# The residual rows gathered into the output buffer before the expert's result is added

## The edit

The residual rows are gathered plainly into `y_out`, before the expert's result of that slot is there, one slot ahead in GpSimd's order. VectorE then adds `o_ps` to them in place. Before, ScalarE copied `o_ps` to `y_out`, and a gather that adds in the DMA came after it. The store is the same. The semaphore `y_based` becomes one for each buffer.

```diff
+            def base_rows(j):
+                pool.wait_ge(token_made, j + 1)
+                wait(pool, y_stored, 16 * (j - 1))
+                nc.gpsimd.indirect_dma_start(out=y_out[j % 2][:], out_offset=None, in_=x2_dram[:, :],
+                                             in_offset=bass.IndirectOffsetOnAxis(ap=token_i[:, j:j + 1], axis=0)).then_inc(y_based[j % 2], 16)
+
             def finish_rows(j):
-                pool.wait_ge(token_made, j + 1)
                 pool.wait_ge(y_made, j + 2)
-                nc.gpsimd.indirect_dma_start(out=y_out[j % 2][:], out_offset=None, in_=x2_dram[:, :],
-                                             in_offset=bass.IndirectOffsetOnAxis(ap=token_i[:, j:j + 1], axis=0),
-                                             compute_op=ALU.add).then_inc(y_based, 16)
-                pool.wait_ge(y_based, 16 * (j + 1))
                 nc.gpsimd.indirect_dma_start(out=out.rearrange("b s h -> (b s) h"),
...
                 token_of_rows(j)
                 if j > 2:
                     finish_rows(j - 3)
-            for j in range(SLOTS - 3, SLOTS):
+                if j > 0:
+                    base_rows(j - 1)
+            finish_rows(SLOTS - 3)
+            base_rows(SLOTS - 1)
+            for j in range(SLOTS - 2, SLOTS):
                 finish_rows(j)
...
-            act.sem_inc(y_made, 1)
...
-            def out_y(j, p):
-                if isinstance(j, int) and j == SLOTS - 1:
-                    act.wait_ge(chunk_used, 3 * KC * SLOTS)
-                else:
-                    act.wait_ge(chunk_used, chunks_through(j + 1, 3 * KC - 1))
-                wait(act, y_stored, 16 * (j - 1))
-                nc.scalar.copy(y_out[p][:], o_ps[:]).then_inc(y_made, 1)
...
-                if not first:
-                    out_y(j - 1, 1 - p)
             steps(act, SLOTS, block)
             down_high(SLOTS, SLOTS - 1, place_of_slot(act, SLOTS - 1))
-            out_y(SLOTS - 1, (SLOTS - 1) % 2)
...
+            dve.sem_inc(y_made, 1)
+
+            def out_y(j, p):
+                dve.wait_ge(chunk_used, 3 * KC * SLOTS if j == SLOTS - 1 else chunks_through(j + 1, 3 * KC - 1))
+                dve.wait_ge(y_based[j % 2], 16 * (j // 2 + 1))
+                nc.vector.tensor_tensor(y_out[p][:], o_ps[:], y_out[p][:], ALU.add).then_inc(y_made, 1)
...
+                if not first:
+                    out_y(j - 1, 1 - p)
             steps(dve, SLOTS, block)
             chunk_low(dve, SLOTS, place_of_slot(dve, SLOTS - 1), DOWN)
+            out_y(SLOTS - 1, (SLOTS - 1) % 2)
```

More of the change, by code:

```diff
@@ L255, in xattn_ffn_kernel @@
         expert_loaded = [sem(f"expert_loaded{e}") for e in range(E)]
-        token_made, y_based, none_zeroed = sem("token_made"), sem("y_based"), sem("none_zeroed")
+        token_made, none_zeroed, y_based = sem("token_made"), sem("none_zeroed"), [sem(f"y_based{p}") for p in range(2)]
         shared_loaded = [sem(f"shared_loaded{i}") for i in range(3)]
```

## The program it belongs to

```python
x = x + xattn(layernorm(x), ctx, ...)
h = layernorm(x)                       # 1792 x 512
logits = h @ router_w                  # 8 experts
expert_idx = argmax(logits); score = sigmoid(max(logits))
xs = h * score[:, None]
for e in range(8):
    xe = where(expert_idx == e, xs, 0)
    out += where(expert_idx == e, (silu(xe @ gate_w[e]) * (xe @ up_w[e])) @ down_w[e], 0)
shared = (silu(h @ shared_gate_w) * (h @ shared_up_w)) @ shared_down_w
x = x + out + shared
```

## Where the time went without the edit

| what | value |
|---|---|
| median of 3 runs | 1431.96 us (1431.54 to 1435.18) |
| the profiled execution's own time | 1434.18 us |
| its span in the profile | 1432.3 us |
| PE busy | 1359.3 us (95%) |
| VectorE (DVE) busy | 1004.1 us (70%) |
| ScalarE (ACT) busy | 821.0 us (57%) |
| GpSimd (POOL) busy | 276.2 us (19%) |
| chain that ended last | PE 90%, DMA 3%, DVE 3%, ACT 2%, issue 1% |

### Its profile

One profiled execution on the slowest core, in us unless ns is written; L12 is line 12 of the kernel. 1 busy time (PEld: TensorE's weight loads), 2 busy tenths in 40 slices (PEclk: granted clock), 3 DMA queues, 4 the chain that ended last, 5 costly groups with the idle time before them and its releaser, 6 DMA issues.

```text
span 1432.3 us, 21899 instructions
## 1 busy us (share of the span) xinstructions
PE 1359.3 (95%) x6927; PEld 1132.9 (79%) x6927; DVE 1004.1 (70%) x2688; ACT 821.0 (57%) x2312; POOL 276.2 (19%) x286
## 2 busy tenths in 40 slices
PE   4899999999999999999999986999999997999994
PEld 3688888888888888888888875888877886777773
DVE  4677787777787787787778777433345333999994
ACT  4466676666676676666666666222122112999994
POOL 2121222212212222122212211000001001234342
PEclk9999999999999999999999997999999999999998
DMA  7107101101111110110110042644435226775331
GB/s 245 47 22 193 55 27 35 48 27 41 42 29 40 48 48 15 48 48 27 35 48 27 20 137 80 220 132 126 132 102 200 89 82 223 234 225 136 77 72 30
DMA packets 116940, 125.73 MB, mean 88 GB/s; under 512 B 41463, under 2 KB 81003, under 8 KB 116202
## 3 DMA queue, kind: packets, MB, share of 16 engines
q1 hardware_dynamic: 103514, 96.94, 22.1%
q0 software_dynamic: 5824, 12.97, 3.9%
q10 hardware_dynamic: 7488, 14.43, 3.0%
HBM read 89.16 MB, written 36.99 MB: 88 GB/s over the span
## 4 chain that ended last, share of the span: by engine, by line
PE 90%; DMA 3%; DVE 3%; ACT 2%; issue 1%; POOL 0%; SPq 0%; ACTq 0%; POOLq 0%; DVEq 0%
PE score_ps L283 12%; PE score_ps L285 11%; PE score_ps L284 11%; PE k_ps L283 6%; PE k_ps L284 6%; PE k_ps L285 6%; PE pT_ps L1278 6%; PE o_ps L283 4%; PE o_ps L285 4%; PE o_ps L284 4%; PE qv_ps L283 4%; PE qv_ps L285 4%; PE qv_ps L284 4%; PE turn_ps L1377 2%; PE turn_ps L1358 1%
## 5 line engine op out<-in xcount | busy, mean ns | idle before, releaser
L1169 DVE CUSTOM_DVE_ANT_0 probs<-score_ps,mask_sb 112x375 f32<-112x375 f32 x256 | 134.4, 544 | 62.5 <-PE score_ps L285 62.5
L1014 POOL TENSOR_TENSOR small<-small,minus_half 112x4 f32<-112x4 f32 x64 | 68.5, 1070 | 540.3 <-DVE small L1184 540.3
L377 DVE TENSOR_TENSOR chunk_lo<-expert_sb,chunk_hi 128x512 fp32r<-128x512 f32 x252 | 159.7, 686 | 14.1 <-ACT chunk_hi L372 13.2
L372 ACT CAST chunk_hi<-expert_sb 128x512 fp32r x252 | 146.6, 620 | 26.1 <-PE o_ps L285 10.3
L1075 ACT ACTIVATE probs<-probs,small 112x375 f32<-112x375 f32 x256 | 152.5, 599 | 15.6 <-DVE small L1238 15.6
L1107 ACT CAST pT_hi<-pT_ps 125x448 fp32r<-125x448 f32 x192 | 96.1, 537 | 89.6 <-PE pT_ps L1278 88.8
L1243 DVE TENSOR_TENSOR pT_lo<-pT_ps,pT_hi 125x448 fp32r<-125x448 f32 x192 | 113.0, 616 | 13.3 <-ACT pT_hi L1107 13.3
L1278 PE MATMUL pT_ps<-ident,probs 112*125 112x112 f32 x768 | 107.3, 276 | 5.5 <-DVE pT_lo L1243 3.1
L1278 PEld LDWEIGHTS pT_ps<-ident,probs 112*125 112x125 f32 x768 | 98.0, 191 | 16.3 <-issue 10.0
L283 PE MATMUL qv_ps<-wq_hi,xT_hi 128*112 128x512 f32 x256 | 105.7, 413 | 0.0
L285 PE MATMUL qv_ps<-wq_hi,xT_lo 128*112 128x512 f32 x256 | 101.0, 395 | 0.0
(11 more groups left out here) (203 smaller groups left out, 3576.1 us busy)
## 6 DMA issues: line engine op xcount, KB each, us to landing
attended<-o_sb SPq DMA_DIRECT2D x64, 224.0 KB, 2.4
at_raw<-attended SPq DMA_DIRECT2D x14, 1024.0 KB, 5.4
ctx_raw<-ctxT SPq DMA_DIRECT2D x16, 750.0 KB, 4.6
xs_rows<-zeros SPq DMA_DIRECT2D x4, 1344.0 KB, 13.1
expert_sb<-expert_gate SPq DMA_DIRECT2D x5, 1024.0 KB, 5.9
expert_sb<-expert_up SPq DMA_DIRECT2D x5, 1024.0 KB, 5.9
expert_sb<-expert_down SPq DMA_DIRECT2D x5, 1024.0 KB, 7.1
block_in<-xs_rows ACTq DMA_DIRECT2D x19, 256.5 KB, 3.3
```

The source lines that it names most:

```text
L372: nc.scalar.copy(chunk_part[k % RING][0][:], chunk_of(held, k)).then_inc(chunk_hi, 1)
L377: nc.vector.tensor_tensor(chunk_part[k % RING][1][:], chunk_of(held, k), chunk_part[k % RING][0][:].bitcast(F32), ALU.subtract).then_inc(c ...
L1169: nc.vector.tensor_tensor_reduce(probs[:, h, :], score_ps[h % 2][0:S, 0:SE], mask_sb[:], 1.0, LOWEST, ALU.add, ALU.max, top[:, h:h + 1]).t ...
```

## A guess before measuring

The prediction took VectorE to become the bound in the expert stage, in place of a full PE. 1432.0 us plus 8 for 20 slots minus 7.5 at the end gave about 1432.5 us, range 1425 to 1440.

## Timing with the edit

The kernel needs nearly the same time, 0.36% more.

The changed kernel took 1438.82 us (median of 8 runs, 1436.94 to 1440.52), the kernel before beside it 1434.11 us (8 runs, 1430.25 to 1436.68). The ratio is 1.0036, with a 95% interval of 1.0021 to 1.0051: slower by about 5 us. The profiled execution has a span of 1436.7 us, 4.4 us more than before.

The account below looks back on a forecast made before the run.

Parts of the forecast that it names:

- no change as the likeliest case: Whole kernel: a time within 0.3% of the kernel before, chance 0.43, against 0.30 for faster and 0.27 for slower.
- a way to about 1439 us: Slots: VectorE keeps its idle time of 0.3 us per slot and waits for a late gather; each slot costs 0.7 us.
- The gain at the end: Last slot: the store follows the last add after roughly 0.8 us, at about 1419 us, so 7.5 us earlier.
- The early gathers: Slots before the end: gathers stay hidden, as buffer reuse runs through the same store and gather, with two slots for it.
- So VectorE becomes the bound: at least 0.33 us more per slot: Expert stage: a sixteenth operation brings VectorE to 39.3 us against PE's 38; 0.45 us if a third of idle time stays.
- this price of 0.60 us for one operation: Expert stage: VectorE's 61 operations filled 36.85 us, so one costs about 0.60 us of the engine.
- ScalarE's relief: Slots: losing a 0.59 us copy, ScalarE casts earlier, taking away part of 12.9 us of idle time before the subtractions.

## Review

### Why the prediction was right in its range and wrong in its reason

The main cause of the slower time: VectorE's new add stands in its in-order queue directly ahead of the first up subtraction, which makes the low part of the first chunk of the up matrix, and PE needs that part for its next matmul. From PE's last gate matmul to its first up matmul it went from 0.35 to 0.91 us in each slot, 0.5 us of it idle. A slot rose from 9.61 to 10.19 us, 11 us in all, against 7.5 us won at the end. With the add moved behind the four up subtractions, and nothing else changed, a slot took 9.66 us and the kernel 0.9951 of the time before (0.9933 to 0.9970). With the add left in its place and the operation beside it moved instead (the low part of the turned middle result), a slot took 9.68 us: the number of operations at that place counts, not the add as such.

- The forecast was 1432.5 us within 1425 to 1440, with no change as the likeliest case. Measured were 1438.82 us, 0.36% over the kernel before: inside the range, but beyond the 0.3% that counted as no change. The forecast was a rise of 0.5 us, and the measured one is 4.7 us by the medians. That the time lies inside the range is owed to the width of the range. The prediction also named a way to about 1439 us, 0.7 us per slot from a VectorE that keeps its idle time under a sixteenth operation and also waits for a late gather. That the time came out near it is luck: a slot rose by 0.58 us, and VectorE waited for no gather.
- The gain at the end was put at 7.5 us, because the last store need not wait for a gather. In the trace the store's start follows the last result by 1.52 us, where it was 9.05 us: 7.53 us. That step held. Applied to the last slot alone it gave 3.9 us (1.4 to 6.4). In that trace the store followed by 2.72 us, as the store of the slot before came into its way, and the last down product took 1.3 us longer at a lower clock.
- The early gathers were said to stay hidden. They do: GpSimd waited 52.8 us for stores to land and VectorE for no gather, and with the add cut to 8 columns and every gather kept, a slot took 9.65 us.
- The step that failed is "So VectorE becomes the bound: at least 0.33 us more per slot". The prediction multiplied VectorE's busy time in a stretch of 38 us, 36.85 us, by 16/15 and took the stretch as four slots. The rise was 0.58 us, and the amount of work was not its reason: with one subtraction elsewhere cut to 8 columns, VectorE had 15 full operations again, and a slot still took 10.09 us. With all 16 in a better order VectorE did fill its stretch (38.00 of 38.00 us), and the slot was 9.66 us, only 0.05 us over the kernel before. Queued back to back, operations of 0.68 us start 0.60 us apart (four chunks in 2.48 us), so sixteen take 9.6 us. The prediction had this price of 0.60 us for one operation and did not use it. Busy time counts the overlap only where operations touch, so scaling it overstates a full queue.
- What the forecast did not do is follow the order of the queue. From the down product VectorE goes on to four gate subtractions, the middle result's low part and the first up subtraction, and then comes PE's up matmul. Before, this took 6.31 us from the first down to the first up matmul (1379.39 to 1385.70), and PE had matmuls for nearly all of it. The margin was nothing: PE's weight load already waited 0.38 us for that first up subtraction. The add made it 6.78 us (1398.15 to 1404.93) in the slot shown and 6.87 us as the median over the slots, against 6.32 us before.
- The expectation that ScalarE's relief would pay part of the loss failed too. ScalarE was busy for 31.95 us of a stretch of 38 us instead of 34.83 and waited more, and VectorE's wait for its casts stayed at 5.9 us, where it had been 6.1 us (1221 to 1412 us of either span).

The Trainium skill, "Perfetto Trace Analysis", section "Optimization Strategy", advises finding the gaps on the engine in question and then which semaphore, set by which instruction, ends them. This case's traces agree: the gap of 0.52 us ahead of PE's first up matmul led straight to the subtraction and to what stood before it. The Trainium skill, "Perfetto Trace Analysis", section "Identifying the Most-Contended Engine", advises taking the engine with the highest occupancy as the one to optimize first, with other measures for TensorE. In this stage that alone would have misled: in the changed kernel VectorE had the highest share (36.79 of 38.00 us), and making its work less away from the critical place changed the slot by only 0.10 us.

### What to carry to other kernels

When an operation moves to an in-order queue that is nearly full, ask first which operation it will stand in front of, and who waits for that one; the price is paid there, and a few places further on it can be next to nothing, here 0.05 us instead of 0.58. Look for waits that are there already, however short: PE's weight load waited 0.38 us for a subtraction, so an operation put ahead of that subtraction was paid in full. To tell "too much work" from "wrong place", thin another operation of the same engine, and move the suspected one: two small edits that answer differently. A gain at the end of a kernel is paid once and a loss in a loop once per turn, here 7.5 us against 19 times 0.58.

### What the runs showed of the hardware that was not expected

The granted clock of TensorE fell in the last down product of the changed kernel, and did not in the profiled execution of the kernel before, though PE idled for about 3 us ahead of it in both. The stretches of the changed kernel, 1423 to 1429 us, PE first, the clock third from the end:

```profile
1423.00:1425.00 2.00, 0.35 (x2) 0.32 (x3) 1.77 (x3) 1.97 (x4) 0.59 (x1) 0.98 0.00 0
1425.00:1427.00 2.00, 2.00 (x6) 1.63 (x5) 1.34 (x3) 0.21 (x1) 0.42 (x1) 0.50 0.06 8
1427.00:1429.00 2.00, 2.00 (x7) 1.40 (x6) 0.00 (x0) 0.00 (x0) 0.00 (x0) 0.67 0.00 0
```

0.50 is the lower of the two levels, 1.2 GHz. From the first of the twelve matmuls to the last result it took 4.63 us (1424.65 to 1429.28), and 3.01 us in the kernel before at a clock of 1.00 (1414.38 to 1417.39): 1.6 us more, which has nothing to do with the add in the slots. The kernel with the change in the last slot alone, whose work is that of the kernel before up to there, showed 0.85 and then 0.50 in the same product, and so the fall is not a mark of the change. The changed kernel with one of VectorE's subtractions cut to 8 columns kept its full rate there, with matmuls 0.23 us apart after 3.01 us of idle time. In all eight traces PE idled for 3.0 to 3.1 us ahead of that product; in six the clock fell, and from the gate-times-up product of slot 20 to the last result it took 10.7 to 11.1 us, and in two it did not, and that took 9.5 us. How often the kernel before meets it, one profile does not tell.

The plain gather cost GpSimd less than the adding one: a median of 1.20 us instead of 2.04 us for the issue, and 4.2 instead of 5.3 us from issue to landing. None of it counts for the time here, as GpSimd is off the path but for the last slot.
